# Router numbers, late pads and ones, one late projection and the sums of expert results, each put at another place in a fused attention and mixture-of-experts kernel

### What does this kernel compute?

```python
xn = layernorm(x)
rel = clip(r[:, None] - r[None, :], -64, 64) + 64
logits = (q @ k.T + rel_k(q, Ek[rel]) + rel_q(k, Eq[rel]) + pos_pos) / 4      # each head
att = softmax(logits) @ v + sum over keys of softmax(logits) * Ev[rel]
probs = softmax(xn @ w_router)                                                # 8 experts
# each token goes to its two best experts; an expert takes at most 128 (first choices first)
ffn = sum over the picks of prob * (gelu(rows_of_expert @ wi[e]) @ wo[e])
out = x + att + ffn
```

### Which lines change?

- The row and slot numbers (`iotas`, now 129 columns in a tile of its own) are loaded with the other constants and no longer at step 0; tile and choice numbers are no longer loaded, and the factors of `tok` are made at step 0 and no longer at step 2.
- The ones under the odd groups' queries (`qa_odd`) come by DMA once the fold's matmuls are done, and no longer from a GpSimd memset.
- The four memset parts on the late half of `keys` are put at steps 6 to 9 of GpSimd's loop, and no longer ahead of step 0. SyncE waits for them at step 14, and no longer at step 0.
- The first projection of queries of heads 8 to 15 stands right behind the fold on TensorE; the three others, and what reads them on ScalarE, GpSimd and VectorE, each come one step earlier.
- The 8 steps of weighted sums go from steps 117 to 124 to steps 126 to 133, and the addition of `acc` behind them (L1615) from step 125 to step 134.

```diff
+PADS_AT = 6
-SUM = SPREAD + 4
+SUM = STEPS - 2
-IOTAS = P + 2 * TOPK * NT + 1
+IOTAS = P + 1
...
 # SyncE
                                 if g == 1 and j == 0:
-                                    sp.wait_ge(late_set, 1)
+                                    sp.wait_ge(fold_done, NCH)
+                                    sp.dma_start(qa_odd[ROW_W:K_ALL].rearrange("k h n -> k (h n)").bitcast(U32), i["ones"]).then_inc(ones_in, 16)
...
                     if 0 <= at < SLOTS:
+                        if at == 0 and g == 1:
+                            sp.wait_ge(late_set, 1)
...
-                    if n == FILL_AT[0]:
-                        sp.dma_start(iotas[:], i["iotas"]).then_inc(iotas_in, 16)
...
                 sp.dma_start(consts[:, CONSTS_FIRST:], i["consts"][:, CONSTS_FIRST:]).then_inc(rest_in, 16)
+                sp.dma_start(iotas[:], i["iotas"]).then_inc(iotas_in, 16)
 # TensorE
                 def scores(n, half):
+                    if n == ST and half:
+                        pe.wait_ge(ones_in, 16)
...
                 for k in range(NCH):
                     fold_chunk(k)
+                pe.wait_ge(fold_act, fold_reads(NCH - 4)[1])
+                project(q_banks[1][0], wq, 1, 0).then_inc(q_done, 1)
...
-                    if n < 2:
-                        project(q_banks[1][n], wq, 1, n).then_inc(q_done, 1)
-                    if n in (2, 4):
-                        ge(pe, k_proj, n // 2)
-                        project(pk[:], wk, 1, n // 2 - 1).then_inc(k_done, 1)
+                    if n == 0:
+                        project(q_banks[1][1], wq, 1, 1).then_inc(q_done, 1)
+                    if n in (1, 3):
+                        ge(pe, k_proj, 1 + n // 2)
+                        project(pk[:], wk, 1, n // 2).then_inc(k_done, 1)
 # GpSimd
                 pool.wait_ge(fold_done, NCH)
-                ones_and_pads(slice(GH, 2 * GH))
-                pool.drain()
-                p.memset(qa_odd[ROW_M:K_ALL].rearrange("k h n -> k (h n)").bitcast(F32), ONE_PAIR).then_inc(late_set, 1)
-                pool.drain()
                 for n in range(END + 1):
                     if n + AHEAD < STEPS:
                         unfold(n + AHEAD)
...
+                    if PADS_AT <= n < PADS_AT + 4:
+                        ins = ones_and_pads(slice(GH, 2 * GH), n - PADS_AT)
+                        if n == PADS_AT + 3:
+                            ins.then_inc(late_set, 1)
+                        pool.drain()
 # VectorE
                     v.scalar_tensor_tensor(gate[:], where[:], float(CAP), gate[:], ALU.is_le, ALU.mult)
+                def numbers_of_picks():
                     dve.wait_ge(iotas_in, 16)
                     v.tensor_scalar(tok[:, :, 0], pickb[:], row_number[:, 0:1], None, ALU.mult)
-                    for c, number in ((1, tile_number), (2, choice_number)):
-                        v.tensor_tensor(tok[:, :, c], pickb[:], number.rearrange("p (k a) -> p k a", a=1).to_broadcast([P, TOPK * NT, E]), ALU.mult)
+                    v.memset(tok[:, 0:NT, 2], 0.0)
+                    v.tensor_copy(tok[:, NT:, 2], pickb[:, NT:])
+                    for k in range(TOPK):
+                        mine = slice(k * NT, (k + 1) * NT)
+                        v.tensor_tensor(tok[:, mine, 1], pickb[:, mine], over_e(iota_e[:, 0:NT]), ALU.mult)
...
-                    if n == 7:
+                    if n == 6:
                         rest_k(1)
-                    if n == 9:
+                    if n == 8:
                         low_k(1)
+                    if n == 0:
+                        numbers_of_picks()
```

More of the change, by code:

```diff
@@ L264, in build @@
         prob, near = sb("prob", [P, NR, WIN]), sb("near", [P, NP, P])
-        slot_is, iotas = over(0, ("slot_is", [P, TOPK * NT, P], BF16), ("iotas", [P, IOTAS], F32))
+        slot_is, = over(0, ("slot_is", [P, TOPK * NT, P], BF16))
         nearT, nearA, out = (sb(n, s) for n, s in (("nearT", [P, QD, P]), ("nearA", [P, QD, P]), ("out", [P, 2, P])))
@@ L300, in build @@
         gate, chosen, where = (sb(n, [P, TOPK, NT]) for n in ("gate", "chosen", "where"))
+        iotas = sb("iotas", [P, IOTAS])
         slot_row, slot_none = sb("slot_row", [P, E]), sb("slot_none", [P, E])
@@ L368, in build @@
         kx_in, k_in, w_row_in, q_in = sem("kx_in"), sem("k_in"), sem("w_row_in"), sem("q_in")
-        late_set, x_rows_set = sem("late_set"), sem("x_rows_set")
+        late_set, x_rows_set, ones_in = sem("late_set"), sem("x_rows_set"), sem("ones_in")
         v_ones, v_done, v_read = (sem(n) for n in ("v_ones", "v_done", "v_read"))
@@ L1131, in _ @@
                         a.activation(hw[:, k % 2], hw[:, k % 2], ACT.Tanh, scale=GELU_B).then_inc(ht_ready, 1)
+                    if n == 0:
+                        evacuate_q(1, 0)
                     if n == 1:
-                        evacuate_q(1, 0)
-                    if n == 2:
                         evacuate_q(1, 1).then_inc(q_proj, 1)
                         high_q(1)
-                    if n == 4:
+                    if n == 3:
                         middle_q(1)
[L1139 to L1142, removed]
+                    if n in (2, 4):
+                        act.wait_ge(k_done, 4 + n // 2)
+                        evacuate_k(1, n // 2 - 1, pk[:]).then_inc(k_proj, 1)
+                    if n == 5:
                         high_k(1)
-                    if n == 8:
+                    if n == 7:
                         middle_k(1)
@@ L1149, in _, with ones_and_pads @@
                 p = nc.gpsimd
-                def ones_and_pads(mine):
+                def ones_and_pads(mine, part):
                     pool.drain()
-                    p.memset(keys[ROW_M:K_ALL, mine].rearrange("k h n -> k (h n)").bitcast(F32), ONE_PAIR)
-                    pool.drain()
-                    p.memset(keys[0:K_ALL, mine, 0:PAD], 0.0)
-                    pool.drain()
-                    p.memset(keys[ROW_M:K_ALL, mine, PAD + S:], 0.0)
-                    pool.drain()
+                    if part == 0:
+                        return p.memset(keys[ROW_M:K_ALL, mine].rearrange("k h n -> k (h n)").bitcast(F32), ONE_PAIR)
+                    if part == 1:
+                        return p.memset(keys[0:K_ALL, mine, 0:PAD], 0.0)
+                    if part == 2:
+                        return p.memset(keys[ROW_M:K_ALL, mine, PAD + S:], 0.0)
                     p.memset(keys[ROW_M:ROW_U, mine, 0:PAD], 1.0)
@@ L1163, in _ @@
                 p.memset(keys_x[KR:K_LEFT, H // 2:].rearrange("k h n -> k (h n)").bitcast(F32), ONE_PAIR).then_inc(x_rows_set, 1)
-                ones_and_pads(slice(0, GH)).then_inc(rows_set, 1)
+                for part in range(4):
+                    ins = ones_and_pads(slice(0, GH), part)
+                ins.then_inc(rows_set, 1)
                 pool.drain()
@@ L1206, in _ @@
                         unfold(n + AHEAD)
-                    if n == 3:
+                    if n == 2:
                         rest_q(1)
-                    if n == 5:
+                    if n == 4:
                         low_q(1)
+                    if PADS_AT <= n < PADS_AT + 4:
[3 more added lines that the diff above has]
+                        pool.drain()
                     ahead = moe_slice(n + GATHER_AHEAD)
@@ L1489, in _ @@
                 add_skewed(0)
-                slot_number, tile_number, choice_number, row_number = (
-                    iotas[:, a:b] for a, b in ((0, P), (P, P + TOPK * NT), (P + TOPK * NT, P + 2 * TOPK * NT), (IOTAS - 1, IOTAS)))
+                slot_number, row_number = iotas[:, 0:P], iotas[:, P:IOTAS]
                 def where_in_experts():
@@ L1670, in layouts @@
         "ones": np.ones((K_ALL - ROW_W, GH * S // 2), np.uint32) * np.uint32(0x3F803F80),
-        "iotas": np.concatenate([np.tile(np.concatenate([np.arange(P) + 1, np.tile(np.arange(NT), TOPK), np.repeat(np.arange(TOPK), NT)])[None], (P, 1)),
-                                 np.arange(P)[:, None] + 1], 1).astype(np.float32),
+        "iotas": np.concatenate([np.tile(np.arange(P) + 1, (P, 1)), np.arange(P)[:, None] + 1], 1).astype(np.float32),
         "consts": side_by_side(CONSTS, P), "tables": side_by_side(TABLES, KX),
```

### What did one profiled run look like?

The page is one execution under the profiler, slowest core; times in us unless marked ns, Lnnn a source line. Parts: engine busy times, 40 slices in busy tenths (PEclk is TensorE's granted clock), DMA queues, the critical chain, the costliest instruction groups (busy, mean ns, idle before and its releaser), DMA issues.

```text
span 494.7 us, 14944 instructions; the slowest of 8 cores (483.7 to 494.7 us)
## 1 busy us (share of the span) xinstructions
PE 426.5 (86%) x5470; PEld 337.1 (68%) x5470; DVE 377.5 (76%) x891; ACT 305.9 (62%) x740; POOL 229.6 (46%) x250
## 2 busy tenths in 40 slices
PE   0999998477999989999899999999899899857785
PEld 0548894134768768788788887878788678645573
DVE  7987286587878877878877888787878877859941
ACT  1453662255766667677677677767676767844572
POOL 6100006441644646666576666666566634523221
PEclk9986887655788879999999999999999989998799
DMA  8488891846676765778779887778884745671122
GB/s 202 173 241 249 237 237 44 270 121 206 169 200 208 248 204 167 197 247 214 222 211 269 234 225 241 196 232 256 262 221 135 208 126 139 200 253 60 54 64 87
DMA packets 103470, 95.59 MB, mean 193 GB/s; under 512 B 6837, under 2 KB 90038, under 8 KB 102621
## 3 DMA queue, kind: packets, MB, share of 16 engines
q1 hardware_dynamic: 101382, 90.22, 62.5%
q0 software_dynamic: 768, 2.10, 1.6%
q10 hardware_dynamic: 1248, 2.31, 1.3%
HBM read 51.28 MB, written 43.32 MB: 191 GB/s over the span
## 4 chain that ended last, share of the span: by engine, by line
PE 56%; DVE 20%; DMA 9%; issue 5%; SPq 4%; ACT 2%; DVEq 1%; POOLq 1%; POOL 0%; ACTq 0%
PE po L723 11%; PE lg L677 8%; PE pk L780 6%; PE pk L790 5%; DVE least L1560 4%; DVE lg L1567 4%; PE tpy L700 4%; PE tpx L687 4%; PE aux L746 3%; DVE xn L1611 2%; PE lg L808 2%; DVE fold L1282 2%; DMA prow<-prob 2%; PE tpy L687 2%; DMA spread<-out_d 2%
## 5 line engine op out<-in xcount | busy, mean ns | idle before, releaser
L1182 POOL TENSOR_TENSOR bandu<-fold,consts 128x256 f32<-128x256 f32 x128 | 105.8, 828 | 148.9 <-DVE nmax L1567 144.7
L1125 ACT ACTIVATE prob<-lg,nmax 128x256 f32<-128x256 f32 x128 | 62.0, 484 | 95.8 <-DVE nmax L1567 90.0
L1567 DVE CUSTOM_DVE_ANT_0 lg<-lg,bandu,least 128x512 f32<-128x512 f32 x128 | 97.1, 759 | 25.5 <-DVE least L1560 18.3
L1115 ACT ACTIVATE probT<-tpx 128x512 f32<-128x512 f32 x128 | 77.2, 603 | 25.3 <-PE tpx L687 24.8
L1560 DVE TENSOR_REDUCE least<-lg 128x1 f32<-128x512 f32 x128 | 87.4, 683 | 0.0
L723 PE MATMUL po<-probT,vals 128*18 128x128 f32 x2048 | 73.2, 287 | 0.7 <-DVE acc L1552 0.6
L677 PE MATMUL lg<-keys,qa_even 96*128 96x128 bf16 (+7 forms) x232 | 54.4, 317 | 13.8 <-DVE least L1560 10.2
L723 PEld LDWEIGHTS po<-probT,vals 128*18 128x18 f32 x2048 | 53.3, 102 | 17.4 <-issue 15.0
L1255 DVE SCALAR_TENSOR_TENSOR tlin<-consts,aux 128x128 f32<-128x128 f32 x113 | 39.0, 350 | 32.5 <-PE aux L644 31.6
L677 PE MATMUL lg<-keys,qa_odd 96*128 96x128 bf16 (+7 forms) x232 | 50.0, 293 | 14.2 <-DVE least L1560 11.7
L700 PE MATMUL tpy<-consts,prob 128*128 128x128 f32 x256 | 52.9, 291 | 1.6 <-ACT probT L1120 1.4
(11 more groups left out here) (228 smaller groups left out, 854.2 us busy)
## 6 DMA issues: line engine op xcount, KB each, us to landing
skew<-tlin SPq DMA_DIRECT2D x32, 512.0 KB, 5.4
prow<-prob SPq DMA_DIRECT2D x96, 128.0 KB, 3.4
fq<-skew SPq DMA_DIRECT2D x16, 512.0 KB, 5.7
near<-prow SPq DMA_DIRECT2D x64, 128.0 KB, 4.3
wi<-in_wi SPq DMA_DIRECT2D x16, 512.0 KB, 6.5
xn<-in_wo SPq DMA_DIRECT2D x16, 512.0 KB, 6.2
keys_x<-opnd_x SPq DMA_DIRECT2D x12, 288.0 KB, 6.1
keys<-opnd_k SPq DMA_DIRECT2D x24, 136.0 KB, 4.3
```

The source lines that it names most:

```text
L1115: a.activation(places(NT // 2, NT), tpx[:], ACT.Exp, scale=-1.0).then_inc(tpx_read, 1)
L1125: a.activation(prob[:, n % NR], bank(near_bank(n))[:, 0:WIN], ACT.Exp, bias=nmax[:, n % NM:n % NM + 1], scale=-1.0).then_inc(prob_ready, 1)
L1182: p.tensor_tensor(bandu[:, n % NF, 0:WIN].rearrange("p (a c) -> p a c", a=2), fold[:, hd, t].rearrange("p (a c) -> p a c", a=1).to_broadca ...
L1567: v.tensor_tensor_reduce(yb, yb, bandu[:, n % NF], 1.0, found, ALU.add, ALU.min, accum_out=nmax[:, n % NM:n % NM + 1]).then_inc(max_ready, 1)
```

### What were the times without the change?

| | before |
|---|---|
| time, median of 3 | 498.19 us |
| the profiled execution's own time | 496.48 us |
| its span, slowest core | 494.7 us |
| spans of the 8 cores | 483.7 to 494.7 us |
| granted clock, dies 0 and 1 | 0.893 and 0.936 |
| busy PE | 426.5 us (86%) |
| busy DVE (VectorE) | 377.5 us (76%) |
| busy ACT (ScalarE) | 305.9 us (62%) |
| busy POOL (GpSimd) | 229.6 us (46%) |

### What was predicted before the run?

At the front VectorE's wait for slot numbers holds the other engines; at the end VectorE sets the pace adding expert results. 498.2 - 6 (front) - 10 (end) = 482 us, put at 483, range 476.5 to 488.5 us.

### What happened to the run time?

The kernel now needs 3.3% less time.

The changed kernel takes 482.21 us, median of 4 runs (481.17 to 484.57), the kernel before 498.37 us (498.17 to 498.62) in the same comparison: ratio 0.9667, 95% interval 0.9645 to 0.9689, so 15.5 to 17.7 us less (16.2 between the medians). The profiled execution took 482.39 us, its span 480.6 us (cores 476.4 to 480.6), clock 0.896 to 0.904 on all eight cores.

The account below looks back on a forecast made before the run.

Parts of the forecast that it names:

- The wait for the slot numbers: Front of the loop: VectorE stands 3.88 us for the slot numbers; loaded early, about 3.9 us go.
- The projection: Front, TensorE: one 3.38 us projection moves into a 2.44 us gap before the last fold reads; 2 us taken.
- The pads: Front, GpSimd: the pads fall in steps where GpSimd has time; no separate size given.
- The old place of the sums: Steps 117 to 126, VectorE: 14.1 us excess, holding 11.3 us of sums, 4.4 us load wait and the addition.
- The new place: End: most sums hide in VectorE's waits; two pairs beside scores and the late addition delaying the first store give back 4 us.
- The rival: End: sums hold up last quads' norms, 11.3 us return, projection delays first scores; about 500 us; slower by over 0.2%: 0.02.

### Why was the prediction right in its total, and where a step of it missed?

The forecast was 483 us (476.5 to 488.5), and 482.21 us was measured. The main cause is the end: the weighted sums of expert results and the wait for their load no longer stand in steps in which VectorE sets the pace. With only the sums put back into their old steps the kernel needed 57.6 us from step 117 to the end, with the change 46.6 us, before the change 57.0 us. The front, the 17 steps of the loop that come first, gave 6.7 us on cores of like clock. Cores differ in clock over the untouched middle, so these 17.2 us are not exactly the 16.2 us between the timed medians. That the total came within 1 us is in part luck: the forecast had the projection 0.9 us too high and did not know of 1.7 us at the front, and it had the old place of the sums some 1 us too low.

**The wait for the slot numbers, 3.9 us forecast to go: right.** With that load alone made early in the old kernel, steps 0 to 17 went from 60.7 to 56.8 us. A wait ahead of which VectorE had nothing else to do, and behind which all others stood, came back whole.

**The projection, 2 us forecast for its move into a gap of TensorE: mis-sized.** It was read from the length of the gap on TensorE (2.44 us) and of the projection (3.38 us). It filled the gap as foreseen, but putting it back cost only 1.1 us. It brings 1.4 us up to step 3 (9.1 us against 10.5) and 0.9 us behind step 5, and 1.2 us go back between steps 3 and 5, where the earlier queries make a GpSimd subtraction run ahead of a VectorE comparison, which then takes 2.57 us and not 1.22.

**The pads (memsets of GpSimd) cost nothing where they went: right, and they cost nothing before by themselves either.** With the memsets ahead of step 0 again but the numbers loaded early, the front took 53.9 and 54.1 us against 54.0. They had cost only because SyncE's request for the numbers stood behind them. Of the front's 6.7 us, 3.9 are the numbers' and 1.1 the projection's; the forecast had no term for the other 1.7 us. They lie between steps 3 and 5 (11.4 us before, 9.7 in the changed kernel with the projection put back), where VectorE's second comparison of slots took 3.14 us before and takes 1.75 since. It took 3.14 where it began behind a GpSimd subtraction. No run isolated this, but with the slot numbers alone made early one core of eight began the comparison ahead of the subtraction: it took 1.75 us there, and those two steps took 9.8 us in place of 11.4 to 11.8.

**The old place of the sums costs 14.1 us: close, put together wrongly.** The forecast took the excess of nine steps over 2.33 us each. In the changed kernel the same nine take 19.2 us, 2.13 each, so 35.05 - 19.2 = 15.8 us went there on the slowest cores. By medians it is 14.9 us (34.1 against 19.2): 8.2 for seven pairs of sums (24.5 us against 16.3 in a run with the wait but only one sum), 4.4 for the step with the wait and its own pair (5.9 us against 1.54), 1.7 for the addition (3.71 against 2.00), and 0.6 for what the wait leaves behind in the next seven steps (16.3 against 15.7). The forecast named the same three, as 11.3, 4.4 and a rest, which is over 15.7 and more than its own excess: the sums cost less than their busy time, as part of it fell into short waits of VectorE (in the seven steps behind the wait 3.1 us without sums, 2.1 with them). Nor was that busy time all work: one sum takes 0.48 us undisturbed and took 748 ns on average in the old place. By these two numbers some 4 of the 16 sums' 12.0 us were meetings with GpSimd (an estimate). The wait itself differs by core, with a step of 4.2 to 7.1 us, so the slowest core's row was no figure for all.

**The new place gives back 4 us: right in size, wrong in reason.** The give-back is 2.2 us between steps 126 and 127 (4.13 us in place of 1.93), which is the sums beside scores, as forecast, though at 2.2 and not 1.3 us for the pair: it began 0.12 us behind a GpSimd multiplication of 1.27 us and took 1.83 us, where an undisturbed pair takes 0.88. The other 2.2 us come from step 127 to the end (21.0 to 23.2), and were put down to the late addition and the first store. That part is small: from the last norm's reciprocal to the end the median went from 4.3 to 4.9 us. The larger part, 1.5 us, goes with TensorE's clock. A kernel that differs from the changed one only in the place of the pads, and not in this stretch, shows both levels, here by core (windows of 8 and 13 us from step 127: engines' busy time, then the granted clock):

```profile
451.95:459.95 8.00, 5.55 (x118) 4.74 (x115) 6.02 (x17) 6.36 (x16) 1.27 (x1) 1.00 0.22 61
459.95:472.95 13.00, 6.95 (x156) 5.22 (x144) 6.77 (x13) 3.50 (x9) 1.28 (x1) 1.00 0.24 84
```

```profile
452.71:460.71 8.00, 5.61 (x74) 4.28 (x71) 4.48 (x15) 5.31 (x14) 0.51 (x1) 0.79 0.31 92
460.71:473.71 13.00, 8.42 (x188) 6.59 (x188) 8.29 (x15) 4.55 (x12) 2.04 (x2) 0.95 0.17 48
```

The first core has 118 matmuls done after 8 us and ends 21.3 us behind step 127; the second has 74 done and ends 23.6 us behind it. The last norm's reciprocal comes 16.7 us behind step 127 on the first, as in the kernel before, and 18.3 on the second. On both, TensorE waits 1.8 us for ScalarE at the start of this stretch, up to 2.0 us behind step 127, as ScalarE stands behind the sums of step 126. The changed kernel itself has a granted clock of 0.86 from step 127 to the end on its slowest core.

All profiled cores together say more. Where TensorE had no such wait (four kernels with the old place or with the wait for the load alone, 32 cores), the clock never went down behind step 127 while TensorE had work, and the last norm came at 16.7 to 17.1 us. Where it had the wait (four kernels, 32 cores), the clock went to the lower of its two levels (0.5) on 19 cores, 0.1 to 1.6 us after TensorE had resumed, and the last norm came at 17.9 to 18.3 us; on the other 13 it came at 16.7. So the wait opens the way to the fall, which costs about 1.5 us, as far as these runs tell (each kernel with the wait has sums at step 126 too, and the two were not taken apart). It does not bring it each time: 18 of the 24 cores with the sums in the new place fell, and one of the 8 with the sums four steps later than before. What decides between them was not found.

**The rival, that the sums hold up the last norms and 11.3 us come back:** it did not come. The last norm's reciprocal came 18.3 us behind step 127's band instruction in place of 16.7, but that is the clock's doing and not the sums': on six cores with the sums in the new place whose clock stayed up it came at 16.7 us. The sums behind step 127 hide whole in VectorE's waits.

The Trainium skill, in "SBUF — State Buffer", section "SBUF: two separate sides", says that VectorE and GpSimd share one port pair under an exclusive lock: when a VectorE instruction with two SBUF inputs meets a GpSimd instruction that reads SBUF, the first to start holds the pair to its end and the other stands. The trace agrees: the comparison took 3.14 and 2.57 us where it started behind GpSimd's subtraction, and 1.22 us with nothing beside it, and it ended 1.1 us behind the subtraction's end each time, about one undisturbed length.

The Trainium skill, in "TensorE: Matmul & The Clock Gate", section "HAM oscillation — how this bites in real kernels", says that a wait for data between groups of matmuls, if it is long enough, brings the clock down, so that the next group starts slow. The traces agree in part: behind the 1.8 us wait the clock fell on 19 of 32 cores and stayed at 1.00 on the others, and where it fell, TensorE had been at work again for 0.1 to 1.6 us.

### What carries over to other kernels?

Work that no one waits for should leave the steps in which its engine sets the pace, but the price of the new place has to be read as well: four steps later would have brought 8.1 of the 10.5 us, as it paid 4.4 us more beside the scores and 2.0 us less at the very end. The order in which two engines reach a meeting counts as well: one VectorE comparison here took 1.2 to 3.1 us by what GpSimd had begun ahead of it. A wait for data is worth its full length where all engines stand behind it; the length of another engine's gap (2.44 us here, 1.1 us gained) is only an upper bound. Look at what a load's request queues behind: here a small DMA waited behind memsets that themselves cost next to nothing.

### What did the runs show of the hardware that was not expected?

- VectorE and GpSimd did not overlap on these instructions, each of which reads two tensors from SBUF: the one that started second ended about as if it had run wholly behind the first. That such a meeting would cost over 1 us in the steps that the change reorders had not been foreseen. The slot comparison takes 1.22 us with nothing beside it. Started at 91.75 us while GpSimd's subtraction ran to 93.24, it ended at 94.32, about 1.1 us after it; started at 96.98 with a subtraction up to 99.05, it ended at 100.12. It goes the other way too: the band multiplication of GpSimd, 0.72 us as a rule, took 1.78 us when it started 0.02 us behind VectorE's 1.22 us addition to `fold`. The addition of 128x1792 took 2.03 us before and 3.08 us after, where GpSimd's 1.28 us `nearA` started 0.09 us ahead of it.
- The granted clock of TensorE in one and the same stretch was 1.00 on some cores and 0.79 on others, and the matmuls of one group of 24 took 0.85 us on a core of the first kind and 1.49 us on one of the second. A single wait of 1.8 us stood ahead of each fall; 32 cores without it had none.
- The load of 2 MB of results, asked for by all cores at about the same step, landed so unevenly that the step that waits for it took 4.0 to 9.7 us in one execution.
